# Zero products between TensorE's real products, a reordered head, and a query computed as one fp32 product

**Profiler page.** The page is one execution under the profiler, slowest core; times in us unless marked ns, Lnnn a source line. Parts: engine busy times, 40 slices in busy tenths (PEclk is TensorE's granted clock), DMA queues, the critical chain, the costliest instruction groups (busy, mean ns, idle before and its releaser), DMA issues.

```text
span 145.1 us, 2615 instructions; the slowest of 8 cores (144.2 to 145.1 us)
## 1 busy us (share of the span) xinstructions
PE 103.4 (71%) x912; PEld 79.2 (55%) x912; DVE 101.9 (70%) x337; ACT 74.6 (51%) x176; POOL 22.2 (15%) x46
## 2 busy tenths in 40 slices
PE   0156754597999999997297689997257077768973
PEld 0134423264899999994175568876122065354562
DVE  1657898699439595658428889978767966665770
ACT  3469452144996644415769889993022220414440
POOL 7340001011000000001003453351210002003000
PEclk9999999999999999999959999999965555555699
DMA  3799999991000000000000000000000000000001
GB/s 97 142 298 281 318 327 309 353 320 80 0 0 0 5 0 0 0 0 2 5 0 0 5 0 5 0 5 0 2 0 0 0 0 5 2 0 0 0 0 36
DMA packets 3136, 9.42 MB, mean 65 GB/s; under 512 B 484, under 2 KB 1124, under 8 KB 3124
## 3 DMA queue, kind: packets, MB, share of 16 engines
q1 hardware_dynamic: 3124, 9.26, 21.1%
HBM read 9.13 MB, written 0.13 MB: 64 GB/s over the span
## 4 chain that ended last, share of the span: by engine, by line
PE 42%; DVE 27%; ACT 18%; issue 7%; DMA 2%; POOL 2%; SPq 0%; ACTq 0%; DVEq 0%
PE bank L1272 10%; PE bank L1264 10%; PE bank L1157 5%; ACT experts L651 5%; PE bank L1143 3%; PE bank L1145 3%; PE bank L1144 3%; DVE experts L1034 3%; ACT experts L644 3%; DMA ctx_turned<-ctx_turned_dram 2%; DVE stats L730 2%; PE bank L1410 2%; POOL rstd L522 1%; PE bank L1375 1%; DVE weights_lo L876 1%
## 5 line engine op out<-in xcount | busy, mean ns | idle before, releaser
L634 ACT ACTIVATE hidden<-bank,vectors 128x256 f32<-128x256 f32 x32 | 13.0, 479 | 8.6 <-PE bank L1264 8.4
L1157 PE MATMUL bank<-identity,normed 128*128 128x128 f32 x14 | 5.1, 422 | 16.7 <-DVE normed L863 10.4
L1272 PE MATMUL bank<-experts,hidden 128*128 128x128 f32 x128 | 16.4, 279 | 0.0
L1272 PEld LDWEIGHTS bank<-experts,hidden 128*128 128x128 f32 x128 | 16.0, 192 | 0.5
L1264 PE MATMUL bank<-qT_affine,experts 128*128 128x256 f32 x64 | 15.4, 386 | 0.0
L1157 PEld LDWEIGHTS bank<-identity,normed 128*128 128x128 f32 x14 | 2.4, 169 | 19.5 <-issue 5.9
L534 POOL TENSOR_TENSOR experts<-experts 128x512 f16<-128x512 f32 x8 | 9.3, 1162 | 21.3 <-ACT experts L651 21.3
L1264 PEld LDWEIGHTS bank<-qT_affine,experts 128*128 128x128 f32 x64 | 11.6, 190 | 1.4
L876 DVE TENSOR_TENSOR weights_lo<-weights_stage,weights_hi 128x512 f16<-128x512 f32 (+3 forms) x12 | 7.4, 641 | 6.6 <-ACT weights_hi L554 6.6
L522 POOL TENSOR_TENSOR rstd<-var_eps,minus_half 128x2 f32<-128x2 f32 x5 | 3.5, 701 | 53.9 <-DVE var_eps L838 33.4
L1034 DVE TENSOR_TENSOR experts<-experts 128x512 f16<-128x512 f32 x8 | 9.9, 1232 | 2.1 <-ACT experts L651 2.1
(11 more groups left out here) (279 smaller groups left out, 291.0 us busy)
## 6 DMA issues: line engine op xcount, KB each, us to landing
experts<-experts_dram SPq DMA_DIRECT2D x8, 512.0 KB, 13.5
weights_stage<-weights_dram SPq DMA_DIRECT2D x2, 512.0 KB, 7.2
weights_stage<-weights_dram SPq DMA_DIRECT2D x1, 832.0 KB, 21.8
weights_stage<-weights_dram SPq DMA_DIRECT2D x1, 708.0 KB, 20.3
weights_stage<-weights_dram SPq DMA_DIRECT2D x1, 640.0 KB, 21.4
fp_weight_rows<-fp_rows_dram SPq DMA_DIRECT2D x1, 576.0 KB, 18.0
weights_stage<-weights_dram SPq DMA_DIRECT2D x1, 424.0 KB, 6.2
bias_rows<-bias_rows_dram SPq DMA_DIRECT2D x1, 131.2 KB
```

The costliest lines, as they stand in the source:

```text
L634: z = a.activation(HF[:, k % NH, i * T:(i + 1) * T], b[:, i * T:(i + 1) * T], ACT.Gelu, bias=VEC[:, m:m + 1], scale=1.0)
L1157: i = nc.tensor.transpose(b[0:rows, n * P:(n + 1) * P], src, IDENT[:, :])
L1272: mm(col(b, j), HF[:, u, h:h + P], w2(k, m), start=m == 0, stop=False)
```

**Old kernel.**

| what | value |
| --- | --- |
| median time, and the three runs | 147.37 us (147.13, 147.37, 154.44) |
| the profiled execution's own time | 147.29 us |
| its span on the slowest core | 145.1 us |
| busy: TensorE, VectorE, ScalarE, GpSimd | 103.4, 101.9, 74.6, 22.2 us |
| chain that ended last: PE, DVE, ACT, issue | 42%, 27%, 18%, 7% |
| TensorE busy in 40 to 60 us | 20.00 of 20 us, granted clock 1.00 |
| TensorE busy in 105 to 135 us | 18.81 of 30 us |
| granted clock in 110 to 135 us, in 135 to 140 us | 0.50, 0.80 |

**Task.**

```python
x = x + jnp.tanh(g_xattn[0]) * _L0_xattn_ref(_layernorm(x), ctx, ...)   # attention over ctx, tanh and sigmoid gates
x = x + jnp.tanh(g_ffn[0]) * _L0_ffn_ref(_layernorm(x), ...)            # linear + top-2 of 8 LoRA experts
x = x + jnp.tanh(g_xattn[1]) * _L1_xattn_ref(_layernorm(x), ctx, ctx)   # q * decayed running sum of ctx * ctx
x = x + jnp.tanh(g_ffn[1]) * _L1_ffn_ref(_layernorm(x), ...)            # top-2 of 8 experts, 128 -> 512 -> 128, gelu
x = x + jnp.tanh(g_xattn[2]) * _L2_xattn_ref(_layernorm(x), ctx, ...)   # 16 heads of 64, scores clipped to +-11
x = x + jnp.tanh(g_ffn[2]) * _L2_ffn_ref(_layernorm(x), ...)            # blockwise FP4 of inputs and weights, silu
x = x + jnp.tanh(g_xattn[3]) * _L3_xattn_ref(_layernorm(x), ctx, ...)   # one head of 128
x = x + jnp.tanh(g_ffn[3]) * _L3_ffn_ref(_layernorm(x), ...)            # top-2 of 8 experts of 64, shared expert
```

```python
q = (lat @ Wq).reshape(b, n, H, D).transpose(0, 2, 1, 3)   # H = 16, D = 64
```

**Change tried.** Three things change. 51 products of a zero tile with itself, 128 x 512 in fp16, are issued by TensorE ahead of nine real steps, into the bank that the real step then overwrites; two groups of seven wait for an event of VectorE first. The weights of the second attention's query are loaded by themselves and no longer split into halves, and the query becomes one fp32 product per 128 columns. In the order of steps, the context's transpose and its halves, the key and value products with their subtractions, and the weight pieces move to later places in the head, and the weight operations are spread differently over the experts.

```diff
-WEIGHTS += [("L3k", D), ("L3v", D), ("L2q", INNER), ("L3q", D), ("L3r", E), ("L3gate", N3), ("L3up", N3), ("L2o", INNER), ("L3d", N3)]
-WHOLE = ("L2o", "L3d")
+WEIGHTS += [("L3k", D), ("L3v", D), ("L3q", D), ("L3r", E), ("L3gate", N3), ("L3up", N3), ("L2q", INNER), ("L2o", INNER), ("L3d", N3)]
+WHOLE = ("L2q", "L2o", "L3d")
...
-LOADS += [("L3k", "L3r"), ("L3gate", "L3up"), ("L2o", "L3d")]
-WHOLE_LOAD = len(LOADS) - 1
+LOADS += [("L2q", "L2q"), ("L3k", "L3r"), ("L3gate", "L3up"), ("L2o", "L3d")]
+QUERY_LOAD, WHOLE_LOAD = EARLY_LOADS, len(LOADS) - 1
...
-WHOLE_TURNS = ("f1", "a3")
+WHOLE_TURNS = ("f1", "a2", "a3")
...
-    o += both("turn_w0") + [("turn_c", 0)] + both("gates0") + [("turn_c_low", 0), ("piece_low", 3), ("k", 0)]
-
-    o += both("combine0") + [("norm", "f0"), ("piece", 4), ("k_low", 0), ("norm_end", "f0"), ("piece_low", 4)] + turn("f0")
-    o += [("logits0", 0), ("base_x", 0), ("piece", 5), ("piece_low", 5), ("route", "0"), ("lora_scale", 0)] + both("lora") + both("base0")
-
-    o += [("k", 1)] + both("add_base0") + [("norm", "a1"), ("k_low", 1), ("k", 2), ("norm_end", "a1")]
-    o += [("norm", "f1"), ("k_low", 2), ("k", 3), ("norm_end", "f1"), ("v", 0), ("v", 1)] + turn("f1")
-    o += [("k_low", 3), ("v_low", 0), ("logits1", 0), ("v_low", 1), ("route", "1"), ("h", 0), ("h", 1), ("h", 2)]
+    o += both("turn_w0") + both("gates0") + [("turn_c", 0), ("piece_low", 3)]
+
+    o += both("combine0") + [("norm", "f0"), ("piece", 4), ("norm_end", "f0"), ("piece_low", 4)] + turn("f0")
+    o += [("turn_c_low", 0), ("logits0", 0), ("base_x", 0), ("route", "0"), ("piece", 5), ("lora_scale", 0)] + both("lora") + both("base0")
+
+    o += [("k", 0), ("k", 1)] + both("add_base0") + [("norm", "a1"), ("k", 2), ("norm_end", "a1")]
+    o += [("norm", "f1"), ("k_low", 0), ("k", 3), ("norm_end", "f1"), ("v", 0)] + turn("f1")
+    o += [("k_low", 1), ("k_low", 2), ("logits1", 0), ("route", "1"), ("h", 0), ("h", 1), ("h", 2), ("k_low", 3), ("v_low", 0), ("piece_low", 5)]
...
-    o += [("v", 2), ("v", 3), ("k3", 0), ("v3", 0), ("add_o", E - 1)]
-
-    o += [("norm", "a2"), ("v_low", 2), ("norm_end", "a2"), ("v_low", 3)] + turn("a2") + [("k3_low", 0), ("bq", 0)]
+    o += [("v", 1), ("v", 2), ("v", 3), ("k3", 0), ("v3", 0), ("add_o", E - 1)]
+
+    o += [("norm", "a2"), ("v_low", 1), ("norm_end", "a2"), ("v_low", 2)] + turn("a2") + [("v_low", 3)] + [("k3_low", 0), ("bq", 0)]
...
+FILLERS = {("turn", ("f2", 0)): [(15, None, 0)], ("turn_h", 0): [(7, "u2_used", TT), (7, "fp4_scaled", TT + 1)], ("turn", ("a3", 0)): [(4, None, 0)],
+            ("turn_p3", 0): [(4, None, 0)], ("turn", ("f3", 0)): [(5, None, 0)], ("logits3", 0): [(2, None, 0)], ("turn_f3", (0, 0)): [(2, None, 0)],
+            ("turn_f3", (0, 1)): [(3, None, 0)], ("turn_f3", (1, 0)): [(2, None, 0)]}
...
                     if n == "a2":
-
-                        b = until_filled(act, "turn", k)
-                        a.activation(col(QTF, j), b[:, 0:P], ACT.Identity, bias=vec("ln_l_b"), scale=vec("ln_l_w"))
-                        a.activation(col(QTH, j), b[:, 0:P], ACT.Identity, bias=vec("ln_l_b"), scale=vec("ln_l_w"))\
-                            .then_inc(EV["qT_high"], 1)
+                        high(("turn", k), col(QTF, j), "qT_whole", bias=vec("ln_l_b"), scale=vec("ln_l_w"))
...
-                    if n == "a2":
-                        dve.wait_ge(EV["qT_high"], no)
-                        V.tensor_tensor(col(QTL, j), col(QTF, j), col(QTH, j), ALU.subtract).then_inc(EV["qT_low"], 1)
-                    elif n not in WHOLE_TURNS:
+                    if n not in WHOLE_TURNS:
...
+            def fillers(step, k):
+
+                b = until_free(*tiles_of(step, k)[0][0])
+                for n, event, value in FILLERS[step, k]:
+                    if event is not None:
+                        pe.wait_ge(EV[event], value)
+                    for _ in range(n):
+                        mm(b[:, :], ZERO[:, 0:P], ZERO[:, :], start=True, stop=True)
...
             for step, k in ORDER:
+                if (step, k) in FILLERS:
+                    fillers(step, k)
...
                     if k == 0:
-                        until_weights("L2q")
-                        pe.wait_ge(EV["qT_low"], turn_no(("a2", TT - 1)))
+                        pe.wait_ge(load_done[QUERY_LOAD], 16)
+                        pe.wait_ge(EV["qT_whole"], turn_no(("a2", TT - 1)))
                     b = until_free("q", k)
                     for i in range(2):
-                        c = (2 * k + i) * P
-                        z = product(b[:, i * T:(i + 1) * T], wh("L2q", c, P), wl("L2q", c, P), QTH[:, :], QTL[:, :])
+                        c = AT["L2q"][0] + (2 * k + i) * P
+                        z = mm(b[:, i * T:(i + 1) * T], STAGE[:, c:c + P], QTF[:, :], start=True, stop=True)
```

More of the change, by code:

```diff
@@ L121, in order_of_steps @@
 def order_of_steps():
-    def pieces(a, z):
-        return [(s, i) for i in range(a, z) for s in ("piece", "piece_low")]
     def turn(name):
@@ L155, in order_of_steps @@
-    o += [("k", 1)] + both("add_base0") + [("norm", "a1"), ("k_low", 1), ("k", 2), ("norm_end", "a1")]
-    o += [("norm", "f1"), ("k_low", 2), ("k", 3), ("norm_end", "f1"), ("v", 0), ("v", 1)] + turn("f1")
-    o += [("k_low", 3), ("v_low", 0), ("logits1", 0), ("v_low", 1), ("route", "1"), ("h", 0), ("h", 1), ("h", 2)]
-    fill = [pieces(6 + 2 * e, min(8 + 2 * e, len(PIECES))) for e in range(E)]
+    o += both("turn_w0") + both("gates0") + [("turn_c", 0), ("piece_low", 3)]
+    o += both("combine0") + [("norm", "f0"), ("piece", 4), ("norm_end", "f0"), ("piece_low", 4)] + turn("f0")
@@ new lines, in order_of_steps @@
+    o += [("turn_c_low", 0), ("logits0", 0), ("base_x", 0), ("route", "0"), ("piece", 5), ("lora_scale", 0)] + both("lora") + both("base0")
+    o += [("k", 0), ("k", 1)] + both("add_base0") + [("norm", "a1"), ("k", 2), ("norm_end", "a1")]
+    o += [("norm", "f1"), ("k_low", 0), ("k", 3), ("norm_end", "f1"), ("v", 0)] + turn("f1")
+    o += [("k_low", 1), ("k_low", 2), ("logits1", 0), ("route", "1"), ("h", 0), ("h", 1), ("h", 2), ("k_low", 3), ("v_low", 0), ("piece_low", 5)]
+    fill = [range(6 + 2 * e, min(8 + 2 * e, len(PIECES))) for e in range(E)]
@@ L161, in order_of_steps @@
+    early = (2, 2, 2, 2, 3, 3, 3, 0)
     for e in range(E):
-        o += [("h", u) for u in (2 * e + 3, 2 * e + 4) if u < NU] + [("o", e)] + fill[e] + weight_ops(2)
-        o += ([("add_o", e - 1)] if e else []) + weight_ops(2)
-    o += [("v", 2), ("v", 3), ("k3", 0), ("v3", 0), ("add_o", E - 1)]
-    o += [("norm", "a2"), ("v_low", 2), ("norm_end", "a2"), ("v_low", 3)] + turn("a2") + [("k3_low", 0), ("bq", 0)]
+        o += [("h", u) for u in (2 * e + 3, 2 * e + 4) if u < NU] + [("o", e)] + [("piece", i) for i in fill[e]] + weight_ops(early[e])
+        o += [("piece_low", i) for i in fill[e]] + ([("add_o", e - 1)] if e else []) + weight_ops(early[e] and 2)
@@ L339, in flamingo_core @@
         ONES = sb("ones", [P, P], F16)
+        ZERO = sb("zeros", [P, 512], F16)
         IDENT = sb("identity", [P, P], F32)
@@ L503, in _ @@
             g.memset(ONES[:, :], 1.0)
+            g.memset(ZERO[:, :], 0.0)
             g.memset(C1H[:, :, D:D + 1], 1.0)
```

**After the run.** Change in run time: -2.8%.

The changed kernel takes 142.99 us (median of 4 runs, 142.81 to 143.34) beside 147.25 us for the kernel before in the same job: a ratio of 0.972, with a 95% interval of 0.969 to 0.975. The gain is 4.3 us. One of the four runs of the kernel before took 154.44 us, in a slower state of the chip, and the ratio leaves it out. The time lies inside the predicted range, above the predicted 140.4 us. The profiled execution took 143.34 us, with a span of 141.3 us on the slowest core.

A forecast was written before the change was run, and what follows sets the result against it. From the second attention's projection on, a chain between VectorE, ScalarE and TensorE, mostly with TensorE at half clock, was taken as the bound. 147.4 - 3.8 (tail) - 2.5 (head) - 1.0 (query) + 0.3 (zero products) gave 140.4 us, range 137.6 to 143.8.

The forecast's parts named there:

- The tail: From the second attention's projection to the end: zero products keep TensorE at 2.4 GHz, shortening real products by about 3.8 us.
- zero products that come late: In the tail's gaps: zero products mostly end inside them (15 take 3.2 of 4.6 us); 0.3 us charged.
- down projection: In the tail: its 1.29 us on the chain halve at full clock, 0.6 us in the sum.
- third attention's scores: In the tail: fp32 score products fall from 1.72 to 0.92 us at full clock, 0.8 us in the sum.
- first gate and up products: In the tail: TensorE's part of them roughly halves at full clock, 0.5 us.
- transposes: In the tail: TensorE's part of the transposes in five places roughly halves at full clock, 0.8 us.
- last feed-forward: At the end of the tail: VectorE takes over as the limit, so only about 0.7 us come back.
- The query: Second attention's fp32 query: drops a ScalarE copy (0.36), VectorE's subtraction (0.30) and another copy from the chain, about 1.0 us.
- The head: Before the experts: the new order takes weight pieces, turned context and keys' evacuation out of the way, 2.5 us in all.
- 0.51 and 0.69 us of a weight piece: In the head, ahead of the first routing: these two parts of one weight piece leave the chain.
- The turned context's way to the first gates: In the head: the turned context leaves the way to the first gates, about 1 us by estimate.
- the recurrence's sum: In the head: the keys' evacuation no longer holds up this sum; no size of its own given.

**Why the prediction held in its range and missed in its sum.**

**Main cause.** The zero products hold TensorE at 2.4 GHz for nearly all real products from the second attention's projection to the end. Taken out of the changed kernel they leave it at 146.51 us, where it takes 142.99 with them: 3.5 us of a gain of 4.1. Put into the kernel before by themselves they give 145.10 us against 147.1: 2.0 us, just under half of it. Step by step, the zero products took 147.1 to 145.10 us, the new order of steps and loads then to 144.85, and the fp32 query to 142.99: 2.0, 0.25 and 1.9 us. The prediction had 3.5 (3.8 less 0.3), 2.5 and 1.0 for these three, 7.0 in all. The time fell inside its range all the same, as the query's surplus made up for a part of what the other two lacked. With the zero products the stretch from the projection's first sum to the last sum takes 38.4 or 38.5 us on each core; without them 39.9 to 42.2 us, with the granted clock at 0.50 through most of it. The Trainium skill, "TensorE: Matmul & The Clock Gate", section "Part 1: The HAM clock gate", says that "the default state is throttled, and activity releases the throttle"; the traces agree: with products of zeros in the gaps one core kept a granted clock of 1.00 in every window from 110 to 118 us, where without them the slowest core had 0.50.

**The tail: the mechanism and the sum held on the slowest core, some terms didn't.** The prediction took 3.8 us for the tail, by halving TensorE's pieces of the chain, and charged 0.3 us for zero products that come late: 3.5 us. Beside the same kernel without them, on the cores that ended last, the chain from the projection's second sum to the last sum shrank from 40.33 to 36.55 us, by 3.78 us. By stage of the chain:

| stage | without, us | with, us | shorter by |
| --- | --- | --- | --- |
| projection's second sum to the tanh of the FP4 feed-forward's gate | 6.33 | 5.75 | 0.58 |
| transpose of the hidden tile and down projection | 2.30 | 1.33 | 0.97 |
| third attention: turn and scores, second tile | 2.22 | 1.67 | 0.55 |
| third attention: exponentials, transpose and values product | 2.31 | 1.76 | 0.55 |
| last turn, routing, gate and up, down, last sum | 12.82 | 11.88 | 0.94 |

The five rows make 3.59 us, and the pieces between them, which hold little TensorE work, the other 0.2. What is late by the zero products themselves is one pair, 0.43 us, in the last row. In the long middle of the tail, the quantization of the hidden tile on VectorE, nothing changed (9.20 against 9.16 us): there the clock was never what the chain waited for.

Term by term, measured against predicted: third attention's scores 0.4 of 0.8 us, down projection 0.6 of 0.6, first gate and up products 0.4 of 0.5, transposes 1.0 of 0.8, values product 0.3 of 0.4, last feed-forward 1.2 of 0.7, zero products that come late 0.4 of 0.3. The scores gave half, as VectorE's work on the first tile took their place between the two tiles. That the sum comes out is in part luck: this miss and the one in the last feed-forward cancel.

What the sum left out is that it was made from one core. In the kernel before the tail took 41.4 to 42.2 us on cores 0, 1, 5 and 7, but only 39.9 to 40.2 us on the other four, which had come to it 1.1 to 2.4 us later; the granted clock from 102 to 139 us was 0.58 to 0.68 on the first four and 0.77 to 0.82 on the others. So half of the cores had only 1.5 to 1.7 us to gain, and one of them had ended just 0.3 us ahead of the slowest: the zero products alone took 2.0 us off the time.

**The query: mechanism right, and worth more than 1.0 us.** The prediction took 1.0 us for the copies and the subtraction that leave the chain; leaving them out brought 0.9 us between experts and scores. The time moved by 1.9 us (144.85 with the old query, 142.99 with the new one), because the clock also stays at full on more cores: it fell at the scores on all eight cores in the kernel before, on five with the new order and the old query, and on two in the kernel after. With nine more zero products there it fell on none, and the time went down by another 0.6 us, to 142.41. The fp32 products themselves are not the faster ones: from scores to projection the best cores need 27.0 us with them and 26.5 with three fp16 products, both at full clock.

**The head: the step that failed.** The prediction gave the new order 2.5 us. With zero products and the old query in both, the timed difference is 0.25 us (145.10 against 144.85), and the mean of the cores' spans over all runs differs by 0.9 us (142.0 against 141.2), a part of it at the scores. In the profiled executions the first expert product starts 0.2 us earlier in the mean (at 35.1 us). The prediction took each piece that leaves the chain at its full length. But in the two places with the large terms these pieces had been hiding something else. The chain of the kernel before had 0.51 and 0.69 us of a weight piece ahead of the routing; in the kernel after the same place reads (chain of waits: start, us, what):

```profile
23.56 0.60 DVE weights_lo L874
...
24.18 0.30 DVE qT_lo L723
24.48 0.14 issue
24.62 0.22 PE bank L1141
...
25.20 0.07 PE bank L1147
25.27 0.02 issue
25.29 0.26 DVE top L938 x2
```

The two pieces are gone from it (the `weights_lo` that is left is another piece's, which ran at this place before too), and in their place stand the routing's own products and their wait, 24.48 to 25.27 us, which had run behind the weight piece. From the start of the turned tile's low halves to the routing's first maximum it was 1.38 us before (23.93 to 25.31) and is 1.11 us now (24.18 to 25.29): 0.27 us for 1.20 predicted. The turned context's way to the first gates, estimated at 1 us, went the same way. With the turned context out of the way, VectorE's two weight pieces, the low half of the weighted context and the gates' products are the chain:

```profile
16.60 1.02 DVE weights_lo L874 x2
17.62 0.21 DVE weightedT_lo L723
17.83 0.05 issue
17.87 0.40 PE bank L1141
...
18.73 0.28 ACT temp L607
```

From the first weighting to the combination it is 3.60 us before and 3.29 us after, 0.3 us for the estimated 1. The third place, the recurrence's sum, gave 0.35 us (from 2.73 to 2.38 us after the first feed-forward's sum), as there a GpSimd power of 0.70 us came next; that is near the 0.3 us which the prediction's sum leaves for it. These three make 0.9 us, of which 0.8 arrived at the first expert product on the chains of the two slowest cores (19.88 us from the first weighting before, 19.10 after). The start of the first expert product hides most of that: the chain starts with the landing of the turned context, 3.46 us after its issue on the slowest core before and 3.90 us on that after. That difference lies within the spread: over the cores of either kernel the landing takes from about 2.1 to 4 us. The experts' stretch got 0.1 us longer with the deferred subtractions (37.7 to 37.8 us, old query in both).

What the head's TensorE pieces cost was set by the clock as well, in both kernels. TensorE ran at half clock until 30 to 34 us, as equal products 0.21 us apart before that time and 0.11 us after it show. In the kernel after, the two cores on which that ended earliest took 19.0 us from the first weighting of the context to the experts, and the two on which it ended latest 19.8 and 19.9. The prediction had no term for this, and no run tried zero products there.

**What the parts cost each other.** Without zero products, the order and the query bring only 0.6 us, and with them 2.1. In the mean of the cores' spans over all runs it is 0.8 us (144.1 to 143.3) and 2.1 us (142.0 to 140.0). The profiled execution without zero products reached the projection's first sum 2.3 us earlier than the kernel before, in the mean of the cores (98.9 against 101.2 us). Its tail gave back 0.9 us of that: it took 41.8 us in place of 40.9, as the clock was at 0.50 for 30 us of it on six of the eight cores. So a gain ahead of the tail was in part taken back by the clock in the tail, and the zero products stop it. The slowest core shows still less of the gain: on it the clock had also fallen at the scores, and it came to the tail only 0.6 us earlier than the slowest core before (100.0 against 100.6 us). What exactly makes a core's clock fall a few microseconds earlier or later stays open; the Trainium skill, "TensorE: Matmul & The Clock Gate", section "Part 1: The HAM clock gate", says that the activity window of the clock gate is free-running and doesn't reset when a kernel starts. The traces agree with that as far as they go: cores with the same program and the same work drop at different points of it.

**What to carry to other kernels.**

Where a chain passes between engines and TensorE idles in it for microseconds, look at the granted clock of the stretch. If it is at half, put products of zeros into the gaps, sized to end before the real product is due, and price them by halving TensorE's pieces of the chain, on every core and not on the slowest one alone. When a piece of work leaves the chain, don't book its length: book the distance to whatever becomes ready next at that place, which in this head was a quarter to a third of the booked length in two places out of three. And time changes ahead of such a stretch with its clock held, or the clock takes back what they gain.

**What the runs showed of the hardware that was not expected.**

The clock need not be kept everywhere. In the kernel after it still fell on seven of eight cores inside the quantization of the hidden tile, as the window of 112 to 114 us on core 0 shows, where all 2.00 us are zero products (start:end, length, busy us of TensorE, of its weight loads, of VectorE, ScalarE and GpSimd with their instructions, then granted clock, DMA share, GB/s):

```profile
112.00:114.00 2.00, 2.00 (x6) 0.69 (x5) 1.88 (x6) 0.99 (x2) 0.00 (x0) 0.50 0.00 0
...
116.00:118.00 2.00, 1.63 (x13) 1.46 (x13) 1.07 (x6) 0.98 (x2) 0.00 (x0) 1.00 0.04 8
```

By 116 us, when the real transposes come, it is back at 1.00, and that core's tail took 38.5 us, the same as on core 1, whose clock was at 1.00 in all those windows. So the fall cost nothing: what counts is the clock at the real products.

The clock can also fall where TensorE was far from idle. On core 7 of the kernel after it fell right at 72 us, after a window of 68 to 72 us with 1.77 of 4 us busy and no gap longer than 1.46 us; on core 2, with 1.85 us busy in the same window and the same longest gap, it held.

A granted clock of 1.00 can also stand where the trace holds no record of the clock. In the kernel before, the windows of core 0 show 1.00 on both sides of 31.1 us (the same columns), and below them stand that core's products one by one (start us, us, engine, line, what):

```profile
28.00:31.00 3.00, 2.69 (x15) 1.98 (x16) 2.60 (x12) 0.74 (x2) 0.63 (x1) 1.00 1.01 320
31.20:33.00 1.80, 1.80 (x14) 1.08 (x12) 1.76 (x9) 1.45 (x3) 0.03 (x1) 1.00 0.91 346
```

```profile
30.62 0.42 PE L1143 MATMUL bank<-normed_ctxT_hi,weights_hi 128*128 128x256 f16 x1
30.84 0.42 PE L1144 MATMUL bank<-normed_ctxT_hi,weights_lo 128*128 128x256 f16 x1
...
31.46 0.27 PE L1145 MATMUL bank<-normed_ctxT_lo,weights_hi 128*128 128x256 f16 x1
31.57 0.27 PE L1143 MATMUL bank<-normed_ctxT_hi,weights_hi 128*128 128x256 f16 x1
```

Products of the same shape follow each other every 0.21 us before that time and every 0.11 us after it: half clock, then full clock. All eight cores of all six profiled kernels run the head at half clock until 30 to 34 us, apart from one stretch of some 3 us between 15 and 24 us on some of them. So where a clock reading matters, check it against the distance between equal products. What the head would gain at full clock was not tried.
